# Attention products on four 32-column groups, weights staged in DRAM, looks at low bits on GpSimd

## The chip, the cores and the metric

The program runs on the eight cores of one Trainium2 chip. Each core has its own 512 queries; all work of a core is independent of the others. The metric is the device time in microseconds of the slowest core. Engines: TensorE (PE; its weight loads PEld), VectorE (DVE), ScalarE (ACT), GpSimd (POOL), SyncE (SP, here a DMA queue).

## What is computed

One post-norm transformer layer on x of shape 2 x 2048 x 256, 16 heads of 16 features, with a covariance-like score and a ternary-weight feed-forward network of width 1024. Cut to what matters:

```python
qc, kc = q - q.mean(-1), k - k.mean(-1)              # q, k, v = x @ Wq, x @ Wk, x @ Wv, by head
scores = einsum(qc, kc) / D + q_var[:, None] * k_var[None, :] / D
x = layernorm(x + (softmax(scores) @ v) @ Wo)
h = silu(lin(x, w1)) * lin(x, w2)
h = gelu(lin(h, h1)); h = gelu(lin(h, h2))
x = layernorm(x + lin(h, w3))                        # lin(x, w) = (x @ w.T) * s
```

## The kernel before

**Scores.** Each q and k row is split into three bf16 parts. A head's score is one product over stacked part rows: 18 rows (16 features, one variance row, one edge row) for each pairing of parts, 108 rows for all six pairings. They lie in SBUF tiles Q and K, one for each side of a head pair; `SLOTS` = 3 pairs are resident. Blocks of rows are loaded from DRAM (`q_rows`, `k_rows`) where the parts were stored.

**Two products of the same scores.** A *row product* (L893) puts 128 queries on partitions and 512 keys along the free axis; VectorE reduces it (L714) to the maximum of each query. It takes only the three heavy pairings, 54 rows, which lie at row 0 for side 0 and at row 64 for side 1. A *unit* is two row products; there are 128. In pairs 0 to 2 both products of a unit are of one side, in pairs 3 to 7 one of each side. Maxima are written back as rows of Q by SP (L408). A *column product* (L911) puts 128 keys on partitions and 512 queries along the free axis, over all 108 or 118 rows (side 1 has a gap of ten rows of zeros), so that Exp on ScalarE (L608) needs no bias. A *weighted sum* (L922) multiplies four Exp tiles with V, each on its own 32 partitions of one PSUM bank.

**Order of the work.** The loop over g has 64 steps: four column products, their Exps, and the weighted sum of the step before. Row products run ahead by a table, `UNITS_BEFORE`: 14 units before the first column product, then at least half a unit per column product, until all 128 are out at step 52 (`TAIL`). In the tail, small fp32 products fill the places between column products: turns (L938), which bring the summed heads to query rows, and transposes (L946). Each engine has its queue in program order; semaphores link them. ps_row has two halves, one unit each; ps_col has three banks.

**Weights.** GpSimd moves the 22 chunks (512 KB each) of the feed-forward weights from DRAM to `w_stage` (L532) and from there to `weights` (L472). A look at the low 16 bits of every weight decides whether plain fp32r products are exact: 24 half chunks on ScalarE between Exps (L618), ten chunks on VectorE after its last reduction (L752). The flag goes through one DMA and is read by TensorE before the feed-forward network.

**The start.** The fourteen items of q and k parts are made by ScalarE (high), VectorE (rest), ScalarE or GpSimd (mid) and VectorE (low), and SP stores them.

## Time and profile before

| | us |
|---|---|
| runs of the kernel, median (lowest to highest) | 357.17 (355.99 to 372.77) |
| the profiled execution's own time | 358.78 |
| its span, slowest core (core 5) | 357.0 |
| spans of the eight cores | 351.8 to 357.0 |
| TensorE busy | 332.6 (93%) |
| VectorE busy | 227.4 (64%) |
| ScalarE busy | 220.1 (62%) |
| GpSimd busy | 47.8 (13%) |

A busy share is an average over stages with different limits. The stages of core 5 are: the start up to 61.38 us, attention with row products up to 216.70, the attention tail up to the last weighted sum at 256.81, and projection, norm and feed-forward network up to 357.0.

### The profile page before, as it was taken

The numbers are of one execution on the slowest core, as the hardware profiler recorded it, in microseconds if no ns is written. First come the engines' busy times: TensorE is split into PE (matmuls) and PEld (weight loads), VectorE is DVE, ScalarE is ACT, GpSimd is POOL, SyncE is SP. The second block draws the span as 40 slices with busy tenths as digits, with TensorE's granted clock in tenths as the row PEclk, the third lists the DMA queues.
The fourth block names the chain that finished last, engine by engine and source line by source line (L and its number), as shares of the span: only waits on it lengthen the run. The fifth ranks groups of instructions, "written<-read, shape, count | busy, mean of one in ns | idle before, by whom it ended". The sixth has DMA issues, their size and how long they took to land.

```text
span 357.0 us, 4663 instructions; the slowest of 8 cores (351.8 to 357.0 us)
## 1 busy us (share of the span) xinstructions
PE 332.6 (93%) x1713; PEld 154.4 (43%) x1713; DVE 227.4 (64%) x310; ACT 220.1 (62%) x434; POOL 47.8 (13%) x88
## 2 busy tenths in 40 slices
PE   6997998999999999999989999999978999999994
PEld 3354245322212222222222222453466888888884
DVE  3662699788888898888878888862154731121225
ACT  1662132566667878888978898878765652423343
POOL 7026106301111211112111111100000000000000
PEclk9999599999999999999999999999999999999998
DMA  7645434287665566675667745610000000000001
GB/s 184 215 140 138 156 119 114 50 233 205 192 198 147 170 192 160 217 199 147 205 162 233 229 123 161 194 59 0 3 4 2 0 2 0 1 0 2 0 0 61
DMA packets 22471, 41.19 MB, mean 115 GB/s; under 512 B 7672, under 2 KB 13600, under 8 KB 22446
## 3 DMA queue, kind: packets, MB, share of 16 engines
q0 software_dynamic: 7200, 23.98, 22.8%
q1 hardware_dynamic: 15246, 16.87, 16.3%
q8 instruction: 16, 0.26, 0.3%
q14 instruction: 9, 0.07, 0.1%
HBM read 24.32 MB, written 4.95 MB: 82 GB/s over the span
## 4 chain that ended last, share of the span: by engine, by line
PE 72%; DVE 10%; ACT 7%; DMA 6%; issue 3%; SPq 2%; ACTq 0%; DVEq 0%
PE ps_row L1047 20%; PE ps_sum L922 16%; PE ps_col L911 14%; PE ps_row L893 11%; DVE part_max L714 6%; PE ps_col L845 4%; ACT probs L608 3%; PE ps_row L938 2%; DMA Q<-q_rows 2%; DMA x_in<-in_x_keys 2%; PE ps_col L1047 2%; DVE rest L696 1%; DMA K<-k_rows 1%; PE ps_col L870 1%; DVE stage L705 1%
## 5 line engine op out<-in xcount | busy, mean ns | idle before, releaser
L714 DVE TENSOR_REDUCE part_max<-ps_row 128x2 f32<-128x1024 f32 x128 | 150.8, 1219 | 34.7 <-PE ps_row L893 34.2
L608 ACT ACTIVATE probs<-ps_col 128x512 f32<-128x512 f32 x256 | 137.3, 601 | 41.5 <-PE ps_col L911 40.2
L911 PE MATMUL ps_col<-Q,K 108*128 108x512 bf16 (+1 forms) x256 | 81.0, 384 | 0.9 <-ACT V L574 0.7
L922 PE MATMUL ps_sum<-probs,V 128*17 128x512 f32 x512 | 67.4, 598 | 3.9 <-ACT probs L608 3.9
L893 PE MATMUL ps_row<-K,Q 54*128 54x512 bf16 x256 | 61.4, 403 | 7.4 <-DVE part_max L714 4.2
L1047 PE MATMUL ps_row<-hid,weights 128*128 128x512 f32 x256 | 58.8, 391 | 0.0
L911 PEld LDWEIGHTS ps_col<-Q,K 108*128 108x128 bf16 (+1 forms) x256 | 21.3, 104 | 75.6 <-ACT probs L608 54.7
L1047 PEld LDWEIGHTS ps_row<-hid,weights 128*128 128x128 f32 x256 | 48.1, 188 | 10.5
L805 DVE TENSOR_TENSOR hid<-raw,hid 128x512 fp32r<-128x512 f32 x24 | 16.5, 689 | 47.4 <-ACT hid L667 47.3
L893 PEld LDWEIGHTS ps_row<-K,Q 54*128 54x128 bf16 x256 | 16.7, 113 | 55.1 <-issue 34.1
L666 ACT ACTIVATE raw<-ps_row,scale 128x512 f32<-128x512 f32 x16 | 11.0, 689 | 36.8 <-PE ps_row L1047 36.8
L532 POOL DMA_DIRECT2D w_stage<-in_ffn_h x16 | 8.4, 528 | 104.6 <-DMA weights<-w_stage 104.6
L845 PE MATMUL ps_col<-x_in,w_c 128*128 128x512 f32 x28 | 18.2, 800 | 2.3 <-DMA x_in<-in_x_keys 2.3
L558 ACT ACTIVATE sq<-ps_col 128x512 f32<-128x512 f32 x7 | 4.2, 597 | 23.5 <-PE ps_col L845 23.4
L922 PEld LDWEIGHTS ps_sum<-probs,V 128*17 128x17 f32 x512 | 8.6, 95 | 21.3 <-ACT probs L608 13.9
L870 PE MATMUL ps_col<-w_in,x_in 128*128 128x256 f32 x64 | 15.7, 389 | 0.0
L618 ACT ACTIVATE low_junk<-weights 128x512 bf16<-128x512 uint16 x24 | 15.3, 636 | 0.0
L870 PEld LDWEIGHTS ps_col<-w_in,x_in 128*128 128x128 f32 x64 | 11.7, 190 | 5.9 <-issue 3.5
L1047 PE MATMUL ps_row<-x1T,weights 128*128 128x512 f32 x56 | 13.0, 391 | 0.0
L472 POOL DMA_DIRECT2D weights<-w_stage x22 | 11.6, 528 | 9.8 <-DMA w_stage<-in_ffn_w 9.8
L574 ACT ACTIVATE V<-ps_col 128x512 f32<-128x512 f32 x8 | 4.8, 595 | 12.4 <-PE ps_col L870 12.4
L1047 PEld LDWEIGHTS ps_row<-x1T,weights 128*128 128x128 f32 x56 | 10.5, 188 | 2.3
(106 smaller groups left out, 249.5 us busy)
## 6 DMA issues: line engine op xcount, KB each, us to landing
weights<-w_stage POOLq DMA_DIRECT2D x22, 512.0 KB, 6.3
w_stage<-in_ffn_h POOLq DMA_DIRECT2D x16, 512.0 KB, 5.2
K<-k_rows SPq DMA_DIRECT2D x16, 216.0 KB
k_rows<-stage SPq DMA_DIRECT2D x8, 384.0 KB, 3.1
w_stage<-in_ffn_w POOLq DMA_DIRECT2D x6, 512.0 KB, 5.3
K<-k_rows SPq DMA_DIRECT2D x15, 144.0 KB
x_in<-in_x_keys SPq DMA_DIRECT2D x4, 512.0 KB, 8.8
K<-k_rows SPq DMA_DIRECT2D x17, 72.0 KB
```

What stands on the lines that cost most here:

```text
L472: pool.dma_start(weights[n][:, :, :].rearrange("p c o -> p (c o)")[:, lo:lo + CHECK].bitcast(F32), w_stage[i][:, :]).then_inc(w_landed[i], ...
L608: nc.scalar.activation(probs[g % 2][:, e, :], ps_col[(4 * g + e) % CRING][:, :], ACT.Exp).then_inc(exp_done, 1)
L618: nc.scalar.activation(low_junk[:, :], low_half(k // 2, slice(k % 2 * CHECK // 2, (k % 2 + 1) * CHECK // 2)), ACT.Copy, accum_out=low_sum[ ...
L666: nc.scalar.activation(raw[o % RAW][:, :], ring[o % FRING], ACT.Gelu, scale=scale[:, 2 + i, o:o + 1]).then_inc(layer_raw[i], 1)
L714: nc.vector.reduce_max(dst, src, AX_X).then_inc(row_free, 1)
L805: nc.vector.tensor_tensor(dst[:, 1, o, :], raw[o % RAW][:, :], dst[:, 0, o, :].bitcast(F32), ALU.subtract).then_inc(lo_done, 1)
L845: ins = nc.tensor.matmul(piece_bank[("F", f)][:, :], w_c[w][:, kc, tile * P:(tile + 1) * P], x_in[:, c, kc, :], start=(kc == 0), stop=(kc ...
L870: ins = nc.tensor.matmul(piece_bank[("V", v)][:, j * E:(j + 1) * E], x_in[:, c, kc, first + j * P:first + (j + 1) * P], w_in[2][:, kc, :], ...
L893: ins = nc.tensor.matmul(ps_row[:, at:at + BANK], Q[p % SLOTS][side][rows, tile:NQ:QT], K[p % SLOTS][side][rows, c * BANK:(c + 1) * BANK], ...
L911: nc.tensor.matmul(ps_col[k % CRING][:, :], K[p % SLOTS][side][rows, tt * P:(tt + 1) * P], Q[p % SLOTS][side][rows, :], start=True, stop=T ...
L922: ins = nc.tensor.matmul(ps_sum[32 * e:32 * e + VD, :], V[:, tt, 2 * (g // 8) + side, :], probs[g % 2][:, e, :], start=(g == first), stop= ...
L1047: ins = nc.tensor.matmul(dst, *pair(c, r), start=(c == 0 and r == 0), stop=(c == chunks - 1 and r == 1))
```

## The change

- Row products, column products and weighted sums all go to 32-column groups: a 128-column product becomes four of 32 columns with the same moving data (L848 and L865 after; the sum is L878). Row products take all 108 rows. The gap rows and their clearing go, and so does the heavy and light split: a side is three loads (`load_side`).
- Four slots instead of three; 16 units ahead of the first column product; at least 9/16 unit per column product instead of 1/2; all units are out at step 49.
- In the tail a weighted sum is split into two halves of 256 queries, behind the third and the fourth column product.
- Weights go DRAM to DRAM (`w_rows`) to SBUF, three chunks ahead, all issued by GpSimd, which also does all 22 looks: for each half chunk a cast and an addition. The looks on ScalarE and VectorE go; VectorE's wait for the looks (`low_seen`) stands behind its copy of headsT, ahead of the second normalise.
- For the last five items mid and low are both on GpSimd.

```diff
-FIRST_LEAD, LEAD = 14, 8
-SLOTS = 3
+FIRST_LEAD, LEAD = 16, 8
+SLOTS = 4
...
-    _ahead += max([1 / 2] + [(min(unit + 1 + LEAD, UNITS) - _ahead) / (4 * quad - _k) for _, _, unit, quad in MAXIMA if 4 * quad > _k])
+    _ahead += max([9 / 16] + [(min(unit + 1 + LEAD, UNITS) - _ahead) / (4 * quad - _k) for _, _, unit, quad in MAXIMA if 4 * quad > _k])
...
+        def load_side(eng, p, side, q, landed, cols=slice(None)):
+
             dst, own = side_rows(p, side, q)
...
+            for b, parts in enumerate(((2, slice(1, 3), slice(0, 3)) if q else (0, slice(0, 2), slice(0, 3)))):
+                eng.dma_start(dst[BLOCKS[b]:BLOCKS[b + 1], cols], own[:, parts, cols]).then_inc(landed, DMA)
...
+            def stage_chunk(m):
+
+                n, lo = chunks[m]
+                if m >= W_RING:
+                    chunk_landed(pool, m - W_RING)
+                pool.dma_start(w_rows[m], t["w"][n].rearrange("p c o -> p (c o)")[:, lo:lo + CHECK]).then_inc(w_staged[m % W_RING], DMA)
+
+            def load_chunk(m):
+                pool.wait_ge(w_staged[m % W_RING], (m // W_RING + 1) * DMA)
+                pool.dma_start(chunk_view(m).bitcast(F32), w_rows[m]).then_inc(w_landed[m % W_RING], DMA)
+
+            def look(m):
+
+                chunk_landed(pool, m)
+                for half in range(2):
+                    part = slice(half * CHECK // 2, (half + 1) * CHECK // 2)
+                    pool.wait_ge(low_seen, 4 * m + 2 * half + 1)
+                    nc.gpsimd.tensor_copy(low_bits[:, :], chunk_view(m)[:, part].bitcast(U16)[:, ::2]).then_inc(low_seen, 1)
+                    pool.wait_ge(low_seen, 4 * m + 2 * half + 2)
+                    nc.gpsimd.tensor_tensor(low_sums[:, :], low_sums[:, :], low_bits[:, :], ALU.add).then_inc(low_seen, 1)
...
+            load_queries(0)
+            load_queries(1)
+            for m in range(EARLY_CHUNKS):
+                stage_chunk(m)
+            for s in range(FIRST_ITEMS, len(ITEMS)):
                 mid(s)
...
+                low(s)
             load_queries(2)
...
+            load_queries(3)
+            wait_stored(pool, range(len(ITEMS)))
+            nc.gpsimd.memset(low_sums[:, :], 0.0).then_inc(low_seen, 1)
+            for m in range(len(chunks)):
+                load_chunk(m)
+                if m + EARLY_CHUNKS < len(chunks):
+                    stage_chunk(m + EARLY_CHUNKS)
+                if m >= 2:
+                    look(m - 2)
...
+            dve.wait_ge(low_seen, 4 * len(chunks) + 1)
+            nc.vector.reduce_max(worst_low[:, :], low_sums[:, :], AX_X).then_inc(worst_made, 1)
             dve.wait_ge(worst_landed, DMA)
...
-                    ins = nc.tensor.matmul(ps_row[:, at:at + BANK], Q[p % SLOTS][side][rows, tile:NQ:QT],
-                                           K[p % SLOTS][side][rows, c * BANK:(c + 1) * BANK], start=True, stop=True)
+                    for quarter in range(0, P, 32):
+                        queries = slice(tile + QT * quarter, min(tile + QT * (quarter + 32), NQ), QT)
+                        ins = nc.tensor.matmul(ps_row[quarter:quarter + 32, at:at + BANK], Q[p % SLOTS][side][0:ROWS, queries],
+                                               K[p % SLOTS][side][0:ROWS, c * BANK:(c + 1) * BANK], start=True, stop=True)
...
-                nc.tensor.matmul(ps_col[k % CRING][:, :], K[p % SLOTS][side][rows, tt * P:(tt + 1) * P], Q[p % SLOTS][side][rows, :],
-                                 start=True, stop=True).then_inc(col_ready, 1)
...
+                for quarter in range(0, P, 32):
+                    ins = nc.tensor.matmul(ps_col[k % CRING][quarter:quarter + 32, :],
+                                           K[p % SLOTS][side][0:ROWS, tt * P + quarter:tt * P + quarter + 32],
+                                           Q[p % SLOTS][side][0:ROWS, :], start=True, stop=True)
+                ins.then_inc(col_ready, 1)
...
-                    if e == 2:
+                    if e == 2 and g - 1 == SUMS[SUM_AT[g - 1]][1]:
                         sum_keys(g - 1)
+                    elif e == 2:
+                        sum_keys(g - 1, slice(0, BANK // 2), True)
+                    elif e == 3 and g - 1 != SUMS[SUM_AT[g - 1]][1]:
+                        sum_keys(g - 1, slice(BANK // 2, BANK))
```

How TensorE's queue moves, in the first attention stage, about one step and a half of pairs 3 and above. Before:

```order
L911 MATMUL ps_col<-Q_83,K_89 128x512 x2
L893 MATMUL ps_row<-K_87,Q_81 128x512
L893 MATMUL ps_row<-K_88,Q_82 128x512
L922 MATMUL ps_sum<-probs_94,V 17x512 x4
L911 MATMUL ps_col<-Q_84,K_90 128x512 x2
L893 MATMUL ps_row<-K_87,Q_81 128x512
L893 MATMUL ps_row<-K_88,Q_82 128x512
```

After, at a place with two units behind a pair of column products:

```order
L878 MATMUL ps_sum<-probs_94,V 17x512 x4
L865 MATMUL ps_col<-Q_84,K_92 32x512 x8
L848 MATMUL ps_row<-K_85,Q_77 32x512 x4
L848 MATMUL ps_row<-K_86,Q_78 32x512 x4
L848 MATMUL ps_row<-K_87,Q_79 32x512 x4
L848 MATMUL ps_row<-K_88,Q_80 32x512 x4
L865 MATMUL ps_col<-Q_83,K_91 32x512 x8
L848 MATMUL ps_row<-K_87,Q_79 32x512 x4
L848 MATMUL ps_row<-K_88,Q_80 32x512 x4
L878 MATMUL ps_sum<-probs_95,V 17x512 x4
```

Each instruction has become four of 32 columns, and the unit rate has gone from one to 9/8 behind each pair of column products.

TensorE in the tail, one step with turns (names as above; acc holds a finished weighted sum). Before:

```order
L911 MATMUL ps_col<-Q_83,K_89 128x512
L938 MATMUL ps_row<-group_sum,acc_102 128x34 x2
L911 MATMUL ps_col<-Q_84,K_90 128x512
L922 MATMUL ps_sum<-probs_94,V 17x512 x4
L911 MATMUL ps_col<-Q_84,K_90 128x512
L938 MATMUL ps_row<-group_sum,acc_102 128x34
```

After:

```order
L895 MATMUL ps_row<-group_sum,acc_103 128x34 x2
L865 MATMUL ps_col<-Q_83,K_91 32x512 x4
L895 MATMUL ps_row<-group_sum,acc_103 128x34
L865 MATMUL ps_col<-Q_83,K_91 32x512 x4
L895 MATMUL ps_row<-group_sum,acc_103 128x34
L865 MATMUL ps_col<-Q_84,K_92 32x512 x4
L878 MATMUL ps_sum<-probs_94,V 17x256 x4
L865 MATMUL ps_col<-Q_84,K_92 32x512 x4
L878 MATMUL ps_sum<-probs_94,V 17x256 x4
```

The turns keep their 128 columns and now stand between products of 32 columns; the sum comes in two halves.

GpSimd's queue per chunk of weights. Before:

```order
L532 DMA w_stage_74<-in_ffn_w 128x1024 [waits w_landed0]
L472 DMA weights_69<-w_stage_75 128x1024 [waits w_staged1]
```

After:

```order
L438 DMA weights1_69<-w_rows 128x1024 [waits w_staged2]
L434 DMA w_rows<-in_ffn_h1 128x1024 [waits w_landed2]
L446 CAST low_bits_117<-weights0_68 128x512 [waits low_seen,w_landed0]
L448 TENSOR_TENSOR low_sums_116<-low_sums_116,low_bits_117 128x512 [waits low_seen]
L446 CAST low_bits_117<-weights0_68 128x512 [waits low_seen]
L448 TENSOR_TENSOR low_sums_116<-low_sums_116,low_bits_117 128x512 [waits low_seen]
```

The load of a chunk now stands behind the look at an earlier one, and the staging behind the landing of the load just issued.

## Rows read from the trace of the kernel before

**Rows 1.** The page's costliest groups: busy, mean ns | idle before, releaser.
```profile
L714 DVE TENSOR_REDUCE part_max<-ps_row 128x2 f32<-128x1024 f32 x128 | 150.8, 1219 | 34.7 <-PE ps_row L893 34.2
```

**Rows 2.** Spans and mean clock, the slowest core and the fastest.
```profile
core 5: 357.0 us, clock 0.983
...
core 7: 351.8 us, clock 0.991
```

**Rows 3.** Busy time by stage, core 5: length, engines with instructions, clock, DMA share, GB/s.
```profile
61.38:216.70 155.32, 147.48 (x822) 35.76 (x826) 131.57 (x137) 120.09 (x248) 23.34 (x44) 1.00 0.62 178
216.70:256.81 40.11, 38.97 (x272) 17.42 (x272) 21.80 (x31) 33.52 (x67) 2.62 (x5) 1.00 0.27 86
256.81:357.00 100.19, 91.51 (x453) 75.05 (x453) 35.04 (x88) 44.35 (x81) 0.00 (x0) 0.99 0.02 6
230.00:240.00 10.00, 10.00 (x83) 6.21 (x84) 8.28 (x9) 8.32 (x16) 0.53 (x1) 1.00 0.31 106
```

**Rows 4.** Timeline of one early step: start, length, instructions, idle before.
```profile
102.40 4.62 DVE L714 TENSOR_REDUCE part_max<-ps_row 128x2 f32<-128x1024 f32 x4
102.49 0.13 PEld L922 LDWEIGHTS ps_sum<-probs,V 128*17 128x17 f32 x8 [0.41 <-ACT probs L608]
102.49 1.05 PE L922 MATMUL ps_sum<-probs,V 128*17 128x512 f32 x8
...
103.47 0.61 PE L911 MATMUL ps_col<-Q,K 108*128 108x512 bf16 x2
...
104.01 0.62 PE L893 MATMUL ps_row<-K,Q 54*128 54x512 bf16 x2
...
104.56 0.61 PE L911 MATMUL ps_col<-Q,K 118*128 118x512 bf16 x2
```

**Rows 5.** Timeline of a later step, pairs 3 and above.
```profile
195.45 0.41 PE L893 MATMUL ps_row<-K,Q 54*128 54x512 bf16 x2
...
195.80 0.61 PE L911 MATMUL ps_col<-Q,K 108*128 108x512 bf16 x2
...
196.93 3.22 ACT L608 ACTIVATE probs<-ps_col 128x512 f32<-128x512 f32 x6
```

**Rows 6.** Timeline of the tail and of its end.
```profile
248.11 0.39 PE L911 MATMUL ps_col<-Q,K 118*128 118x512 bf16 x1
...
248.34 0.53 PE L938 MATMUL ps_row<-group_sum,acc 128*128 128x34 f32 x4
...
248.71 0.38 PE L911 MATMUL ps_col<-Q,K 108*128 108x512 bf16 x1
...
256.31 0.31 DVE L759 RECIPROCAL rden<-ps_row 128x24 f32<-128x24 f32 x1 [8.84 <-PE ps_row L938]
...
256.81 1.05 PE L922 MATMUL ps_sum<-probs,V 128*17 128x512 f32 x8 [0.54 <-ACT probs L608]
...
257.80 1.13 PE L952 MATMUL ps_col<-wo,headsT 128*128 128x256 f32 x4
258.76 0.97 PE L938 MATMUL ps_row<-group_sum,acc_last 128*128 128x34 f32 x8
```

**Rows 7.** Timeline of GpSimd: a cast, the last staging, its landing.
```profile
60.26 0.61 POOL L494 CAST stage<-rest 128x512 bf16<-128x512 f32 x1 [2.19 <-DVE rest L696]
...
226.20 0.53 POOL L532 DMA_DIRECT2D w_stage<-in_ffn_w  x1 [5.36 <-DMA weights<-w_stage]
...
231.33 0.53 POOL L472 DMA_DIRECT2D weights<-w_stage  x1 [4.08 <-DMA w_stage<-in_ffn_w]
```

**Rows 8.** DMA issues of the page: count, KB each, median us to landing.
```profile
weights<-w_stage POOLq DMA_DIRECT2D x22, 512.0 KB, 6.3
w_stage<-in_ffn_h POOLq DMA_DIRECT2D x16, 512.0 KB, 5.2
...
k_rows<-stage SPq DMA_DIRECT2D x8, 384.0 KB, 3.1
```

**Rows 9.** Timeline of the start: the first row products.
```profile
33.95 1.54 PE L893 MATMUL ps_row<-K,Q 54*128 54x512 bf16 x4 [2.29 <-DMA K<-k_rows]
```

More of the change, by code:

```diff
@@ L111 @@
 TURN_SLOT = {}
+MAX_QUAD = [next(g for g in range(QUADS + 1) if UNITS_BEFORE[4 * g] > unit) for _, _, unit, _ in MAXIMA]
 _first = [(g, e) for g in range(TAIL, QUADS - 6) for e in (0, 1, 3) if (g, e) >= (TAIL, 2)]
@@ L152 @@
 CHECK = 1024
-W_STAGE = 2
-LOOKS = 12
-LOOK_AT = {48 + 7 * k: k for k in range(2 * LOOKS)}
+W_RING = 3
+EARLY_CHUNKS = 3
 def build_layer(nc, t):
@@ L444, in _ @@
             for n in range(2, len(MAXIMA)):
-                while p < PAIRS - SLOTS and 8 * (p + 1) < MAXIMA[n][3] - LEAD // 2:
+                while p < PAIRS - SLOTS and 8 * (p + 1) <= MAX_QUAD[n]:
                     sp.wait_ge(exp_done, 32 * (p + 1))
-                    load_pair(sp, p + SLOTS)
+                    for side in range(2):
+                        load_side(sp, p + SLOTS, side, False, k_landed[p % SLOTS])
+                        load_side(sp, p + SLOTS, side, True, q_landed[p % SLOTS])
                     p += 1
@@ new lines, in mid, with low @@
+            def mid(s):
+                rows = item_rows(s)
+                pool.wait_ge(rest_made, s + 1)
+                if s > FIRST_ITEMS:
+                    pool.wait_ge(lo_made, s)
+                pool.wait_ge(stored[s - STAGE], store_count(s - STAGE) * DMA)
+                nc.gpsimd.tensor_copy(stage[s % STAGE][rows, 1, :], rest[s % 2][rows, :]).then_inc(pool_mid, 1)
+            def low(s):
+                rows = item_rows(s)
+                pool.wait_ge(pool_mid, s - FIRST_ITEMS + 1)
+                nc.gpsimd.tensor_tensor(stage[s % STAGE][rows, 2, :], rest[s % 2][rows, :], stage[s % STAGE][rows, 1, :],
+                                        ALU.subtract).then_inc(lo_made, 1)
@@ L475, in _, with load_queries @@
+            def load_queries(p):
+                for side in range(2):
+                    load_side(pool, p, side, True, q_first if p == 0 and side == 0 else first_q[p])
+            nc.gpsimd.memset(V[:, :, :, D:VD], 1.0).then_inc(eps_set, 1)
+            pool.wait_ge(eps_set, 1)
+            nc.gpsimd.memset(eps[:, :], EPS).then_inc(eps_set, 1)
+            pool.wait_ge(eps_set, 2)
             edge_k, edge_q = K[SLOTS - 1][0][0:HT, :], Q[SLOTS - 1][0][0:HT, :]
@@ L478, in _ @@
             pool.wait_ge(edge_set, 2)
+            pool.wait_ge(x_landed[0], DMA)
             for tile in range(2):
@@ L508, in _ @@
-            for s in range(HALF_ITEMS, FIRST_ITEMS - 1):
-                mid(s)
             wait_stored(pool, Q_ITEMS)
             pool.wait_ge(edge_stored, 4 * DMA)
-            load_heavy(pool, 0, 0, True, q_first)
-            mid(FIRST_ITEMS - 1)
-            load_heavy(pool, 0, 1, True, first_q_heavy[0])
-            for side in range(2):
-                load_light(pool, 0, side, True, first_q_light[0])
-            pool.wait_ge(pool_mid, FIRST_ITEMS - HALF_ITEMS)
-            for i in range(1, SLOTS):
-                clear_gap(i)
@@ L591, in _ @@
             copy_v(0)
-            for s in range(HALF_ITEMS, FIRST_ITEMS):
-                high(s)
-            for v in range(1, 4):
-                copy_v(v)
+            high(HALF_ITEMS)
+            high(HALF_ITEMS + 1)
+            mid(HALF_ITEMS)
+            mid(HALF_ITEMS + 1)
+            high(FIRST_ITEMS - 1)
+            copy_v(1)
+            mid(FIRST_ITEMS - 1)
+            copy_v(2)
+            copy_v(3)
             for s in range(FIRST_ITEMS, LAST_ITEM):
@@ L921, in sum_keys @@
                 for e, (side, tt) in enumerate(quad_steps(g)):
-                    ins = nc.tensor.matmul(ps_sum[32 * e:32 * e + VD, :], V[:, tt, 2 * (g // 8) + side, :], probs[g % 2][:, e, :],
-                                           start=(g == first), stop=(g == last))
-                ins.then_inc(pv_done, 1)
+                    ins = nc.tensor.matmul(ps_sum[32 * e:32 * e + VD, queries], V[:, tt, 2 * (g // 8) + side, :], probs[g % 2][:, e, queries],
+                                           start=(g == first), stop=(g == last and not more))
+                if not more:
+                    ins.then_inc(pv_done, 1)
             def turn(n, j):
@@ L980, in _ @@
             values(3)
-            for f in range(FIRST_F, FIRST_F + KC):
+            feature(FIRST_F)
+            rows(2)
+            for f in range(FIRST_F + 1, FIRST_F + KC):
                 feature(f)
@@ L1087, in ffn @@
                             layer_lo[1], j == 0).then_inc(down_made, 1)
-            for m in range(len(chunks) - W_STAGE, len(chunks)):
+            for m in range(len(chunks) - W_RING, len(chunks)):
                 chunk_landed(pe, m)
```

203 lines of the change are left out of this document (53 added, 150 removed).

## The prediction

> **What bounds the kernel now.** I read the cores first [rows 2]: the slowest, core 5, takes 357.0 us against 351.8 for core 7, and its mean clock is a little lower. The profiled execution took 358.78 us, 1.8 more than that span; it lies 1.6 over the median of the runs shown (357.17). Then the stages [rows 3], cut at the first column product (61.38), at the weighted sum of step 48 (216.70) and at the last weighted sum (256.81). "Step" is one pass of g: four column products, four Exps, one weighted sum. In the first attention stage TensorE is busy 147.5 of 155.3 us and VectorE 131.6; in the tail TensorE 39.0 of 40.1. The others wait for TensorE: VectorE's reductions (L714) sat 34.2 us behind row products [rows 1]. After 256.81 come 100.2 us that the change leaves alone but for one wait.
>
> What TensorE does with its time is in the timeline [rows 4]. A weighted sum starts at 102.49 and the next column product at 103.47: 0.98 us. Its eight products run four at a time on 32-column groups, two rounds of 0.427, 0.853 in all. A pair of column products takes 0.54 (103.47 to 104.01), a pair of row products of one unit 0.55 (104.01 to 104.56). At the granted clock of 1.00 [rows 3], the 2.4 GHz level, 512 columns are 0.213 us; I take 0.2155 from start to start (a column product at 248.11 lets the next instruction start at 248.34 [rows 6]). Thus **each change between kinds of product costs 0.10 to 0.13 us**, and a step of the first pairs has five. The Trainium skill, TensorEngine Tiling (Array Packing), Key Properties, says that changing the tiling mode drains the engine; the rows agree, with 0.1 us each.
>
> **The first 49 steps.** After the change all three kinds use four 32-column groups. Per step, four column products, 2.25 units and a sum: 4 x 0.2155 + 2.25 x 2 x 0.2155 + 0.853 = 2.69 us, if four 32-column bf16 products side by side take what one 128-column product does. The nearest row says yes: in [rows 4] eight weight loads are issued within 0.13 us and the four groups stream together; there the later weights were loaded while earlier products of the same rows were in flight. A unit of pairs 3 to 7 now costs more: its two sides ran side by side (195.45 to 195.80 for both, 0.35 with the change of mode [rows 5]) and now take 0.43 one after the other. So the late steps gain less (2.73 now, at 2 units) than the early ones (3.1 to 4.0). TensorE's floor for 49 steps: 196 column products and 112 units of two, 420 x 0.2155 = 90.5, and 49 x 0.853 = 41.8, together 132.3 us, against 155.3 now.
>
> That floor is not reached, because **VectorE is the next thing late**. It reduces the same units: four in 4.62 us [rows 4], 1.155 each, so 112 need 129.4, and with the small maxima its load is the 131.6 that [rows 3] shows already. Two engines, each full for 132 us, linked by two PSUM halves, cannot both run without waiting. The order now puts one unit behind each pair of column products and two behind every eighth pair. At that place the second unit needs the half whose product started 0.86 us earlier, which VectorE frees 1.9 us after that start (product 0.43, about 0.2 until it begins, 1.22 for itself): TensorE, there at 1.29, waits 0.6, and the next unit up to 0.5 more. That is about 1.1 us in four steps, 13.5 in 49. I take 146 us: 9 less than now. Bounds: 132.3 without any wait; 155 if the saved changes of mode all become waits for VectorE. ScalarE has 4 x 0.537 = 2.15 us of Exps a step (six in 3.22 [rows 5]) and hides; losing its 24 looks at low bits (0.6 + 0.2 each) frees nothing on the path.
>
> **The tail, 15 steps.** Here the change costs. The turns (L938) stand between column products. Today both are 128 columns wide and follow each other without a gap: 248.11 column, 248.34 four instructions that make two turns, 248.71 column [rows 6]. Now each stretch of turns or transposes lies between 32-column products: a change of mode in (0.1), the first fp32 weight load uncovered (0.1: after the sum of 256.81, four 256-column products take from 257.80 to 258.76, 0.96 for 0.85 of streaming), and a change back (0.1). There are 39 such stretches in the 15 steps. Sum: 14 steps x (4 x 0.2155 + 0.853) = 24.0, 39 x 0.30 = 11.7, 44 turns and transposes x 0.16 = 7.0, and step 58, which has none, at ScalarE's 2.15: 44.9 us, against 40.1 now. That is 4.8 given back. If 32-column and 128-column modes cost nothing to change, it is 11.7 less; no row supports it. Halving the weighted sum into two sets of queries moves the same streaming.
>
> **The start.** The Q and K blocks come whole (three loads) where the first row product needed two. It waited 2.3 us for K at 33.95 [rows 9]. GpSimd's queue now issues twelve Q loads and three DRAM-to-DRAM stagings before its first cast, SP stores item 6 and no longer item 7 before the first K load. The three stagings of 512 KB can sit in front of K for some us; VectorE loses five subtractions (to GpSimd) and gains two units before the first column product. I set the sum at +0.5 us and bound it by -3 and +5: the half-speed stretch that core 5 had there is in the second bound and its absence in the first. Two units more before the first column product are in this; the 112 above are the rest.
>
> Sum: -9.3 + 4.8 + 0.5 = **-4 us**, a span of 353, an execution of 354.8, and 353 to 354 against the median of the runs. I say 354.
>
> **GpSimd's chain, which must hide.** It now stages, loads and looks. Per chunk: load issue and landing L, stage issue 0.53 [rows 7], then a look of four operations, two casts and two two-input additions; the next load is issued only behind the look. The cast is 0.61 [rows 7]. No row has a two-input GpSimd operation: between one cast (0.61) and two (1.22, it reads twice as much); I take 1.22, so a look is 3.8 us with its waits, and 2.5 at least. L: 3.1 (384 KB stores [rows 8]) to 5.2 (the 512 KB loads, which today fly with a second 512 KB [rows 8]); the load issued at 226.20 was in at 231.33 with another beside it [rows 7]. I take 4.3. The chain starts when the last mid, two times six Q loads and the stores are through, about 67 us; 19 x (4.3 + 0.53) + 1.6 + 22 x 3.8 = 177, so it ends at 244. VectorE needs it before the second normalise (256.31 now [rows 6], 252 then), with 3.5 us for maximum, DMA and flag: 248 is the deadline. It hides by 4 us, no more. The Trainium skill, GPSIMD Engine Reference, section 3.1, gives about 2.6 cycles an element for a two-input add; an estimate by that page is 1.1 to 1.3 us, the upper end, and no run here shows it.
>
> **Rivals.**
> A. *TensorE is fed too slowly* (slower). A step now has 68 column and row instructions and 16 of the sum: 84 in 2.7 us, one each 32 ns, and 27 ns in a run of row products. The densest ten us of the trace have 167 instructions, 60 ns each [rows 3], so nothing long shows such a rate; for it speaks only the short burst of eight loads in 0.13 us [rows 4]. It decides from 27 ns an instruction. At 35 ns a product set takes 0.28: 420 x 0.065 = 27 us, of which some 8 replace waits for VectorE, and 5 more in the tail: 377. At 31 ns, 365. In the same direction lies a rule of the Trainium skill, TensorE: Matmul & The Clock Gate, Part 3: a weight load overlaps products in flight only when the row groups differ, and here they never do. By it each set of four would wait for its loads. Those last 0.1 us by [rows 4], so 420 x 0.1 = 42 us and 391 in all; the same rows speak against it, since the later loads there ended long before the first products did, and it has 0.02 of A's chance. Chance of A 0.20.
> B. *The looks end late* (slower). L = 5.2 gives 261, L = 6.3 (the median of today's moves) 282. Each us past 248 is a us of the span, and TensorE, idle by then, restarts at half clock, some 3 us: 368 to 390. For: a deadline only 4 us off and K loads on the same DMA engines. Against: a chunk now flies mostly alone. Chance 0.16.
> C. *VectorE's waits stay small*, and both floors are nearly met: 136 instead of 146, with L at its low end: 344. For: its load is no higher than now. Chance 0.15.
> D. *The start slips* by the stagings, 4 us and one more stretch at half clock: 360. Chance 0.07.
> The forecast has 0.42.
>
> **The numbers.** Forecast 354, its own range 347 to 361. A reaches 365 to 377 and more, B 360 and up, C 340 to 347. The range that leaves out a tenth on each side is 343 to 375. A measurement tells 2% here, 350 and 364. Faster: C and a quarter of the forecast, 0.25; slower: A, B and little of D, 0.34; the rest 0.41.
>
> **What would show it.** Right: steps of the first stage near 2.6 us with one of 3.5 in four, row products waiting for VectorE; column pairs 0.43 apart with no gap at the sums; tail steps of 3.0 us; the look's last addition before 248. Wrong: sets of four products more than 0.23 apart (A); the flag's maximum after 250 and TensorE idle behind turn 10 (B); first column product after 64 us (D). It would also be wrong if four 32-column bf16 streams cannot be read at full rate at once, which no row of bf16 shows.

## The result, and the profile after

The changed kernel is slower: 382.39 us median of 4 runs (379.50 to 387.38) against 364.92 for the kernel before on the same occasion; the ratio of the runs is **1.070, with a 95% interval of 1.055 to 1.084**. (The chip sometimes slows one die in a run, in either kernel; every comparison here leaves such runs and such cores out, so that its ratio need not be that of two medians.) The prediction was 354 us, range 343 to 375. The profiled execution took 383.6 us.

The cores first, as in [rows 2]: core 1 is the slowest, but all are slow, so the cause is in the program.

```profile
core 0: 373.0 us, clock 0.966
core 1: 381.8 us, clock 0.960
```

The stages of core 1: first attention stage, tail, the rest, and then the first 17.45 us of that rest. Columns as in [rows 3]: length, PE, PEld, DVE, ACT and POOL busy with their instructions, granted clock, DMA share, GB/s.

```profile
64.76:214.26 149.50, 142.14 (x2086) 54.33 (x2082) 136.10 (x140) 106.31 (x203) 66.19 (x88) 1.00 0.53 155
214.26:259.29 45.03, 44.45 (x553) 22.90 (x545) 4.09 (x11) 35.93 (x64) 26.59 (x33) 1.00 0.42 119
259.29:381.80 122.51, 95.32 (x454) 77.43 (x453) 36.40 (x91) 44.33 (x81) 16.28 (x19) 0.92 0.04 14
259.29:276.74 17.45, 2.11 (x13) 0.81 (x12) 0.00 (x0) 2.08 (x3) 16.28 (x19) 0.69 0.19 60
```

I cut both kernels at the first column product, at the first column product of step 49, and at the last weighted sum. Before, core 5, those are at 61.38, 215.39 and 256.81 (the first stage of [rows 3] ends at the sum inside step 49, 1.3 us later). The forecasts are as they were given, on the cut of [rows 3]; on this cut the same times, 146 and 44.9, are -8.0 and +3.5, with the same sum.

| us | before | after | difference | forecast |
|---|---|---|---|---|
| start | 61.4 | 64.8 | +3.4 | +0.5 |
| 49 steps | 154.0 | 149.5 | -4.5 | -9.3 |
| tail | 41.4 | 45.0 | +3.6 | +4.8 |
| after the last sum | 100.2 | 122.5 | +22.3 | 0 |
| span | 357.0 | 381.8 | +24.8 | -4 |

Up to the last sum the change gains or loses little. The 22 us lie behind it, where GpSimd is busy 16.28 of 17.45 us and TensorE 2.11. The page's chain that ended last, by engine and by line, and the costliest groups that answer to [rows 1] and to this place:

```profile
POOL 29%; PE 28%; issue 24%; DMA 11%; DVE 3%; ACT 2%; SPq 1%; POOLq 0%; ACTq 0%
...
L448 POOL TENSOR_TENSOR low_sums<-low_sums,low_bits 128x512 f32<-128x512 f32 x44 | 56.0, 1272 | 3.6
...
L446 POOL CAST low_bits<-weights 128x512 f32<-128x512 uint16 x44 | 27.1, 616 | 1.7
...
L895 PE MATMUL ps_row<-group_sum,acc_own 128*128 128x34 f32 x8 | 1.9, 405 | 19.5 <-DVE heads L714 19.5
...
L723 DVE TENSOR_REDUCE worst_low<-low_sums 128x1 int32<-128x512 f32 x1 | 0.7, 686 | 28.4 <-POOL low_sums L448 28.4
```

An engine with 35% busy time sets the end. The timeline where it does so: GpSimd's last addition, VectorE's maximum and DMA, the normalise, and the first product that had waited for it.

```profile
275.48 1.26 POOL L448 TENSOR_TENSOR low_sums<-low_sums,low_bits 128x512 f32<-128x512 f32 x1
276.77 0.69 DVE L723 TENSOR_REDUCE worst_low<-low_sums 128x1 int32<-128x512 f32 x1 [28.38 <-POOL low_sums L448]
...
279.44 0.27 DVE L725 TENSOR_REDUCE flag<-worst_row 1x1 int32<-1x128 int32 x1 [1.98 <-DMA worst_row<-worst_low]
279.64 0.28 DVE L711 RECIPROCAL rden<-ps_row 128x24 f32<-128x24 f32 x1
...
280.86 1.89 PE L895 MATMUL ps_row<-group_sum,acc_own 128*128 128x34 f32 x8 [19.46 <-DVE heads L714]
```

And one period of GpSimd's chain, with the sum of what it waited for in the whole run (view of waits: us in total, times, longest):

```profile
126.68 0.54 POOL L434 DMA_DIRECT2D w_rows<-in_ffn_h  x1 [6.41 <-DMA weights<-w_rows]
127.21 0.62 POOL L446 CAST low_bits<-weights 128x512 f32<-128x512 uint16 x1
127.92 1.28 POOL L448 TENSOR_TENSOR low_sums<-low_sums,low_bits 128x512 f32<-128x512 f32 x1
129.27 0.61 POOL L446 CAST low_bits<-weights 128x512 f32<-128x512 uint16 x1
129.96 1.29 POOL L448 TENSOR_TENSOR low_sums<-low_sums,low_bits 128x512 f32<-128x512 f32 x1
131.19 0.56 POOL L438 DMA_DIRECT2D weights<-w_rows  x1
```
```profile
POOL w_rows L434 <- DMA weights<-w_rows: 97.6, 19, 11.0
```

The wait at L434 is for the chunk whose load was issued only just ahead of it: nothing of the flight is covered, and the look stands behind. The chain starts at 68.6 us. Per chunk it takes the load's issue 0.56, the landing 97.6 / 19 = 5.14, the next staging's issue 0.53, and a look of 4.0 (127.21 to 131.19): 68.6 + 19 x 6.23 + 22 x 4.0 + 1.7 for three more issues = 276.7, and the last addition ends at 276.7. From there to the end are 105.1 us.

### The profile page after: what moved, and what is told of

It is laid out like the page before. It is cut to its first block, busy times and chain, and to the rows that moved or that the text cites. A ratio compares the mean times of both kernels' runs of the same rounds, so it can differ in the third digit from the quotient of the medians.

```text
span 381.8 us, 7960 instructions; the slowest of 8 cores (373.0 to 381.8 us)
## 1 busy us (share of the span) xinstructions
PE 335.2 (88%) x3353; PEld 181.0 (47%) x3353; DVE 213.9 (56%) x294; ACT 210.4 (55%) x389; POOL 134.6 (35%) x179
## 4 chain that ended last, share of the span: by engine, by line
POOL 29%; PE 28%; issue 24%; DMA 11%; DVE 3%; ACT 2%; SPq 1%; POOLq 0%; ACTq 0%
PE ps_row L1010 19%; POOL low_sums L448 14%; POOL low_bits L446 7%; DMA weights<-w_rows 5%; POOL w_rows L434 3%; PE ps_col L799 2%; POOL weights L438 2%; DMA K<-k_rows 2%; DMA k_rows<-stage 2%; DMA x_in<-in_x_keys 2%; PE ps_col L1010 1%; POOL Q L328 1%; PE ps_row L848 1%; PE ps_col L824 1%; DVE rest L657 1%
## 5 line engine op out<-in xcount | busy, mean ns | idle before, releaser
L672 DVE TENSOR_REDUCE part_max<-ps_row 128x2 f32<-128x1024 f32 x128 | 150.3, 1219 | 23.5 <-PE ps_row L848 23.5
L848 PE MATMUL ps_row<-K,Q 108*32 108x512 bf16 x1024 | 77.0, 387 | 14.2 <-DMA K<-k_rows 8.2
L865 PE MATMUL ps_col<-Q,K 108*32 108x512 bf16 x1024 | 84.0, 382 | 0.6 <-ACT probs L576 0.6
L878 PE MATMUL ps_sum<-probs,V 128*17 128x512 f32 (+1 forms) x616 | 68.6, 520 | 1.4 <-ACT probs L576 1.4
L448 POOL TENSOR_TENSOR low_sums<-low_sums,low_bits 128x512 f32<-128x512 f32 x44 | 56.0, 1272 | 3.6
L865 PEld LDWEIGHTS ps_col<-Q,K 108*32 108x32 bf16 x1024 | 27.2, 95 | 54.3 <-ACT probs L576 37.5
L848 PEld LDWEIGHTS ps_row<-K,Q 108*32 108x32 bf16 x1024 | 26.9, 110 | 47.9 <-DVE part_max L672 21.0
L434 POOL DMA_DIRECT2D w_rows<-in_ffn_h x16 | 8.6, 536 | 83.1 <-DMA weights<-w_rows 83.1
L627 ACT ACTIVATE raw<-ps_row,scale 128x512 f32<-128x512 f32 x16 | 11.0, 690 | 37.7 <-PE ps_row L1010 37.7
L446 POOL CAST low_bits<-weights 128x512 f32<-128x512 uint16 x44 | 27.1, 616 | 1.7
L878 PEld LDWEIGHTS ps_sum<-probs,V 128*17 128x17 f32 x616 | 16.5, 97 | 17.0 <-ACT acc L545 4.2
L328 POOL DMA_DIRECT2D Q<-q_rows x24 | 13.8, 730 | 13.4 <-DMA q_rows<-stage 13.4
```

The lines of the kernel that those rows point to most:

```text
L328: eng.dma_start(dst[BLOCKS[b]:BLOCKS[b + 1], cols], own[:, parts, cols]).then_inc(landed, DMA)
L434: pool.dma_start(w_rows[m], t["w"][n].rearrange("p c o -> p (c o)")[:, lo:lo + CHECK]).then_inc(w_staged[m % W_RING], DMA)
L446: nc.gpsimd.tensor_copy(low_bits[:, :], chunk_view(m)[:, part].bitcast(U16)[:, ::2]).then_inc(low_seen, 1)
L448: nc.gpsimd.tensor_tensor(low_sums[:, :], low_sums[:, :], low_bits[:, :], ALU.add).then_inc(low_seen, 1)
L672: nc.vector.reduce_max(dst, src, AX_X).then_inc(row_free, 1)
L848: ins = nc.tensor.matmul(ps_row[quarter:quarter + 32, at:at + BANK], Q[p % SLOTS][side][0:ROWS, queries], K[p % SLOTS][side][0:ROWS, c * B ...
```

## The experiments

**Leaving the looks out.** The kernel does no look; the sums that they would fill stay at the zeros of the clearing, so the flag always says "exact".

```diff
                 load_chunk(m)
                 if m + EARLY_CHUNKS < len(chunks):
                     stage_chunk(m + EARLY_CHUNKS)
-                if m >= 2:
-                    look(m - 2)
-            look(len(chunks) - 2)
-            look(len(chunks) - 1)
...
-            dve.wait_ge(low_seen, 4 * len(chunks) + 1)
+            dve.wait_ge(low_seen, 1)
```

> The changed kernel without the 22 looks on GpSimd; the sum that the flag is taken from stays at its zeros, so the low bits are not looked at. Staging, loads, products and order are as changed. Theory (the looks end late and hold the second normalise): GpSimd's chain shrinks by 22 x 4.0 = 88 us and ends near 190; nothing waits for it, TensorE goes from the last weighted sum straight on, and the span is first column 64.8 + 194.5 to the last weighted sum + 100.2 = 359 to 360, execution 361. Rival (TensorE fed too slowly, or clock): no more than 5 us come off, above 375.

Measured: 364.98 us in one execution. The slowest core, 5, has its last sum at 261.2 and its end at 363.2, 102.0 behind it, where the changed kernel had 122.5. The 49 steps take 149.5 to 151.6 on the eight cores, the tail 45.0 on all. The transfers alone end in time: the last load is issued at 217.1, later than the 190 expected for the chain, since each landing was waited for 6.5 us (122.8 in 19) where the changed kernel waited 5.1. What is left over the kernel before is the start and the tail.

**The look ahead of the wait.** Same operations, same transfers, one position moved: GpSimd looks at chunk m - 2 while chunk m flies, and only then waits for it.

```diff
                 load_chunk(m)
-                if m + EARLY_CHUNKS < len(chunks):
-                    stage_chunk(m + EARLY_CHUNKS)
                 if m >= 2:
                     look(m - 2)
+                if m + EARLY_CHUNKS < len(chunks):
+                    stage_chunk(m + EARLY_CHUNKS)
```

> The changed kernel with one line moved: the look at chunk m-2 stands between the issue of load m and the staging of m+3, which waits for that load. All looks are made. Theory (landing and look add up, 5.7 + 0.5 + 4.0 per chunk): now only the larger counts, 5.7 + 0.5 or so, 19 x 6.3 = 120 us and five looks behind the loop, and the chain ends near 69 + 120 + 12 = 200; time as without looks, 361. Rival (GpSimd's looks slow VectorE or the DMA queue itself): first attention stage longer than without looks, by 2 us or more.

Measured: 366.42 and 367.12 us, cores 360.4 to 364.6. All 44 additions are there (1274 ns each); on core 0 the last one ends at 237.45 (230 to 240 on the eight cores) where core 1 of the changed kernel had 276.74, and the wait for landings has shrunk:

```profile
POOL w_rows L434 <- DMA weights<-w_rows: 58.4, 19, 12.7
```

The span fell by 17.2 us. What cost them was not the work of the looks but its place in the queue, behind a wait that it could have covered; this kernel is as fast as the one with no looks at all, within about 2 us.

Two things came out otherwise than expected. The chain ends at 237 and not near 200: a load, its look, the rest of the flight and the next staging add up to 0.56 + 4.0 + 58.4 / 19 + 0.53 = 8.2 us instead of 6.3. A load is now issued right behind a staging, as with the looks left out, and its landing takes 7 to 7.6 us with the issue, against 5.7 where a look stood between the two; whether it is the staging that slows it was not tested by itself. And the rival of a longer first stage came true beside the theory: 150.3 to 155.5 us, with a median of 153, against 149.5 to 151.6 without looks. Which of GpSimd's looks or the denser moves does that was not parted.

**The early stagings later.** On top of the last kernel, the three stagings of the start go behind GpSimd's mid and low parts.

```diff
-            for m in range(EARLY_CHUNKS):
-                stage_chunk(m)
             for s in range(FIRST_ITEMS, len(ITEMS)):
                 mid(s)
...
                 low(s)
+            for m in range(EARLY_CHUNKS):
+                stage_chunk(m)
             load_queries(2)
```

> As the one before, and the three early stagings go behind the five mids and lows of GpSimd instead of ahead. Theory (1.5 MB of staging fills the DMA engines at 30 to 37 us and delays the stores of K parts and so the second half of the first K block): the 7.5 us wait at unit 4 falls to 2 or less, TensorE keeps its clock, first column product at 58 to 60 instead of 64.8, time 355 to 357. Rival (the K block is late for its own three loads and the order of stores): first column stays at 63 to 65, time 361.

This one is read from the traces. In the changed kernel, core 1, the second half of K came late. The three stagings go out at 30.10; the stores of k rows issued from 28.59 on had to land before SP could issue the K load, at 36.94, and TensorE stood still and then ran at half clock (the last row: 40 to 50 us, clock 0.54, the level of 1.2 GHz; the row above it, 30 to 40 us, has the DMA engines busy 0.91 of the time). The timeline of the three queues, and the two rows by window:

```profile
29.21 1.44 SPq L356 DMA_DIRECT2D k_rows<-stage  x2
...
30.10 2.05 POOL L434 DMA_DIRECT2D w_rows<-in_ffn_w  x3
...
36.94 4.22 SPq L328 DMA_DIRECT2D K<-k_rows  x6
...
45.46 1.90 PE L848 MATMUL ps_row<-K,Q 108*32 108x512 bf16 x16 [7.49 <-DMA K<-k_rows]
```
```profile
30.00:40.00 10.00, 7.29 (x43) 2.31 (x42) 6.59 (x7) 3.44 (x7) 5.77 (x9) 1.00 0.91 169
40.00:50.00 10.00, 4.54 (x19) 1.64 (x20) 2.36 (x2) 0.00 (x0) 1.65 (x2) 0.54 0.78 258
```

With the stagings later the same row product waits 0.33 us on core 3, the slowest, and the first column product comes at 53.3 to 57.7 us on the eight cores instead of 62.4 to 65.3. But the times were 365.95 and 364.85 instead of the 355 to 357 expected, little won. Step 8 now waits for its row maxima:

```profile
39.16 0.63 PE L848 MATMUL ps_row<-K,Q 108*32 108x512 bf16 x8 [0.33 <-DMA K<-k_rows]
...
60.83 10.25 SPq L328 DMA_DIRECT2D K<-k_rows  x12
...
75.32 7.85 SPq L369 DMA_DIRECT2D Q<-max_part  x4
...
90.11 1.04 PE L865 MATMUL ps_col<-Q,K 108*32 108x512 bf16 x8 [7.66 <-DMA Q<-max_part]
```

In SP's queue twelve K loads (two slots, the second not needed for long) and six loads of constants stand ahead of the small DMAs of maxima. The row at 75.32 joins four of them, and its 7.85 us are not time of issuing: the two for step 8 are issued at 75.32 and 76.48, and the other two, for later steps, wait 4.0 us for VectorE and go out at 81.75 and 82.67. VectorE had the maxima of step 8 ready at 70.9. They lost 4.4 us in the queue, and then landed only at 83.4 and 90.1, 8.1 and 13.6 us after their issues, while the constants issued ahead of them landed at 76 to 90 us. In the changed kernel the same maxima landed at 90.3, 0.4 us before step 8 began (90.65): the late start had hidden this. The 49 steps take 155.4 to 162.4, with a stretch at half clock.

**A wide tail.** On top of that kernel, from step 49 on column products have 128 columns again, and a weighted sum is not split.

```diff
+                step = P if g >= TAIL else 32
-                for quarter in range(0, P, 32):
+                for quarter in range(0, P, step):
...
-                    if e == 2 and g - 1 == SUMS[SUM_AT[g - 1]][1]:
+                    if e == 2:
```

> As the one before, and from step 49 on column products are one of 128 columns again and the weighted sum is not halved. Theory (39 changes of mode around turns and transposes): the 15 tail steps fall from 45 to 37 or 40 us, time 349 to 352. Rival (the tail is bound by the Exps and turns themselves): 44 to 45 us, time as the one before.

Measured: ratio to before 1.004 (0.999 to 1.008), with times of 358.92 to 362.93 us. The tail is 38.2 us on every core, 6.8 less, within the 37 to 40 expected; the time is not (349 to 352), since the wait at step 8 stays (10.9 us in two on the slowest core). Two neighbouring column products with one turn between, in the changed kernel and then here:

```profile
229.85 0.40 PE L865 MATMUL ps_col<-Q,K 108*32 108x512 bf16 x4
230.18 0.40 PE L895 MATMUL ps_row<-group_sum,acc 128*128 128x17 f32 x2
230.51 0.40 PE L865 MATMUL ps_col<-Q,K 108*32 108x512 bf16 x4
```
```profile
240.05 0.39 PE L866 MATMUL ps_col<-Q,K 108*128 108x512 bf16 x1
240.28 0.29 PE L896 MATMUL ps_row<-group_sum,acc 128*128 128x17 f32 x2
240.42 0.38 PE L866 MATMUL ps_col<-Q,K 108*128 108x512 bf16 x1
```

From column to column 0.66 against 0.37 us: a stretch between narrow products costs 0.29, and 39 stretches cost 11.3. The unsplit sum gives about 0.23 a step back to the changes of mode around it (column to sum 0.32 at 241.13, sum to column 0.99, against 0.21 and 0.86), 3.5 in 15 steps. That leaves 7.8, of which 6.8 are measured.

**SP's order.** On top of the wide tail, the loads for slot 3 go behind the maxima of step 8, and the constants behind three more.

```diff
-            load_keys(3)
-            for dst, name in (... constants ...):
-                sp.dma_start(dst, ...).then_inc(late_landed, DMA)
...
                 store_max(n)
+                if n == 2:
+                    load_keys(3)
+                if n == 5:
+                    for dst, name in (... constants ...):
+                        sp.dma_start(dst, ...).then_inc(late_landed, DMA)
```

> The wide-tail kernel with SP's queue re-ordered: the K block of pair 3 goes behind the third write-back of maxima and the six late constants behind the sixth, instead of ahead of the third. Theory (the write-backs of maxima for step 8 stand behind 12 K loads and the constants; four tiny DMAs took 7.9 us to issue and TensorE waited 8 us at step 8): the stall at 82 to 90 us goes, steps up to 49 take 149 to 150 us instead of 154 to 163, time 351 to 353. Rival (the chunk loads and the three stagings, now at the same time, fill the DMA engines and hold the write-backs): a wait of 4 us or more stays at step 8, time 356 or more.

Measured: 352.38 and 352.54 us, ratio **0.986 (0.981 to 0.991)**, the first kernel that beats the one before, by less than 2%. On cores 4 to 7 the 49 steps take 150.4 to 152.8 us instead of 157.1 to 160.9 on the same cores of the last kernel, and on core 4 the longest wait for maxima is 1.7 us. There the maxima of step 8 are issued at 70.11 and 70.69, as soon as they are ready, and land 5.6 and 7.6 us later.

**Units placed one by one.** The same kernel, but a unit may stand behind every column product, not only behind every second, and the sum goes behind the third.

```diff
-                for half in range(2):
-                    for e in (2 * half, 2 * half + 1):
-                        column(g, e)
-                    for _ in range(UNITS_BEFORE[4 * g + 2 * half], UNITS_BEFORE[4 * g + 2 * half + 2]):
+                for e in range(4):
+                    column(g, e)
+                    for _ in range(UNITS_BEFORE[4 * g + e], UNITS_BEFORE[4 * g + e + 1]):
...
-                    if half == 0 and g:
+                    if e == 2 and g:
```

> As the one before, and in the first 49 steps each column product is followed by the units that the table has due there, one at a time, and the weighted sum stands behind the third column product. Theory (the coupling of TensorE and VectorE over two PSUM halves costs about 13 us over the floor of 132): the 49 steps fall to 141 to 144 us, time 345 to 348. Rival (VectorE's load alone sets the pace): 148 to 150 as before.

Measured: 349.74 and 347.09 us. The 49 steps take 144.8 to 147.1 us on five cores and 149.8 to 154.6 on the other three; 141 to 144 were expected. On cores 4, 5 and 6 that is 5.3 to 5.7 us less than before this edit. Placing the units and moving the sum were not parted. The tail takes 37.7. On core 1 the looks end at 239.2, and TensorE waits 3.2 us for the normalise behind them: even in this order the chain hides with nothing to spare on some cores.

**128 columns for both score products.** The kernel of "SP's order" with row and column products of 128 columns over the same 108 rows; only the sums use four groups.

```diff
-                    for quarter in range(0, P, 32):
-                        ins = nc.tensor.matmul(ps_row[quarter:quarter + 32, ...], Q[...][side][0:ROWS, queries], ...)
+                    ins = nc.tensor.matmul(ps_row[:, at:at + BANK], Q[...][side][0:ROWS, tile:NQ:QT], ...)
...
-                step = P if g >= TAIL else 32
+                step = P
```

> As e5_sp_order, but row and column products are single ones of 128 columns over the same 108 rows everywhere; only the weighted sums use 32-column groups. Theory (0.1 us for each change of mode, two changes a step, partly hidden by TensorE's waits for VectorE): 49 steps take 149 + 49 x 0.2 less what the waits absorb, 152 to 157 us, time 354 to 359. Rival (four groups of 32 columns save nothing that a 128-column product would not have, because VectorE sets the pace): 149 to 151, time as e5_sp_order.

Measured: ratio 1.010 (1.006 to 1.014) to before, so 1.010 / 0.986 = 1.024 to the kernel with narrow products. The 49 steps take 159.1 to 162.4 us against 150.4 to 152.8, more than the 152 to 157 expected. A sum and what stands around it in both (the changed kernel, then this one; where the narrow kernel has x8, two sets of four, the wide one has x2, two products):

```profile
172.93 0.60 PE L848 MATMUL ps_row<-K,Q 108*32 108x512 bf16 x8
173.36 1.03 PE L878 MATMUL ps_sum<-probs,V 128*17 128x512 f32 x8
174.22 0.61 PE L865 MATMUL ps_col<-Q,K 108*32 108x512 bf16 x8
174.65 0.60 PE L848 MATMUL ps_row<-K,Q 108*32 108x512 bf16 x8
175.74 0.63 PE L848 MATMUL ps_row<-K,Q 108*32 108x512 bf16 x8 [0.48 <-DVE part_max L672]
```
```profile
149.71 1.05 PE L879 MATMUL ps_sum<-probs,V 128*17 128x512 f32 x8
150.69 0.61 PE L866 MATMUL ps_col<-Q,K 108*128 108x512 bf16 x2
...
152.57 0.62 PE L848 MATMUL ps_row<-K,Q 108*128 108x512 bf16 x2
153.12 1.05 PE L879 MATMUL ps_sum<-probs,V 128*17 128x512 f32 x8
```

Rows to sum take 0.43 against 0.55, sum to column 0.86 against 0.98: the way into the sum's groups and out of them is 0.2 us dearer in a step. From a column pair to a row pair both take 0.43 to 0.44 in most steps: products of 128 columns that both have 108 rows follow each other without the 0.1 us that the kernel before paid between 108 and 54 rows (0.54 [rows 4]). Core by core (4 to 7) this stage is 6.4 to 8.8 us longer. That is what the narrow groups are for, and the change needs them: with wide products over 108 rows the stage is also longer than in the kernel before (153.2 to 154.0 us), whose late units cost 0.34 a pair and here 0.43.

**Even units, SP's queue as the change had it.** The kernel of "units placed one by one" with SP's two edits taken back, to part the last two gains.

```diff
                     for _ in range(UNITS_BEFORE[4 * g + e], UNITS_BEFORE[4 * g + e + 1]):
...
+            load_keys(3)
+            for dst, name in (... constants ...):
...
-                if n == 2:
-                    load_keys(3)
-                if n == 5:
-                    ...
```

> The wide-tail kernel with the even placing of units alone, SP's queue as changed. Theory: the even placing takes off 5 us of the steps that follow the stall at step 8, and the stall of 8 us stays on some cores; steps to 49 take 150 to 156 us. Rival: the stall goes too, since the units and so the maxima are ready earlier.

Measured: 354.6 us, 49 steps 152.6 to 158.3, with a stretch at half clock between 83 and 96 us on all cores: the wait at step 8 stays (the longest is 3.7 us on core 5, 6.6 on core 0) until SP's order is mended. The 5 to 7.5 us between it and the kernel with both edits fit the 6 us between "a wide tail" and "SP's order" (1.004 - 0.986 of 358), so the two gains seem to add, which one execution does not settle.

**The best kernel again.** The kernel of "units placed one by one", unchanged, for an interval.

> The kernel of e6_even_units once more, unchanged, for an interval. Its two undisturbed executions were 347.09 and 349.74 against 356.7 to 358.6 of the kernel before, a ratio near 0.974. I expect 346 to 350 and a ratio of 0.965 to 0.98, the looks' last addition before 245 us and the last weighted sum at 240 to 250 us. If the ratio is above 0.985 the two executions were lucky ones, and placing the units one by one gives nothing beyond e5_sp_order.

Measured: 349.19 us median of 7 runs, ratio **0.975 (0.971 to 0.979)**. A core in its middle, 5, by stage; GpSimd's last addition ends at 234.7 on the slowest core:

```profile
55.40:202.30 146.90, 141.09 (x2087) 54.98 (x2080) 138.52 (x140) 109.86 (x205) 90.45 (x117) 1.00 0.66 192
202.30:240.00 37.70, 36.94 (x271) 17.46 (x268) 5.03 (x15) 32.31 (x63) 21.07 (x25) 1.00 0.25 72
240.00:340.70 100.70, 93.04 (x453) 75.30 (x453) 35.06 (x88) 44.43 (x81) 0.00 (x0) 0.99 0.02 6
```

On core 5, TensorE and VectorE are both busy 94 to 96% of the first stage. The slowest core still loses 3.3 us to one wait for maxima and a stretch at half clock at 70 us.

**The best kernel with the look order put back.** One position is moved, the other way.

```diff
                 load_chunk(m)
+                if m + EARLY_CHUNKS < len(chunks):
+                    stage_chunk(m + EARLY_CHUNKS)
                 if m >= 2:
                     look(m - 2)
-                if m + EARLY_CHUNKS < len(chunks):
-                    stage_chunk(m + EARLY_CHUNKS)
```

> The same kernel with one thing put back as the change had it: the staging of chunk m + 3, and with it the wait for the landing of chunk m, ahead of the look at chunk m - 2. If the serial chain was what cost the changed kernel its 20 us, this chain ends at 68.6 + 19 x (5.7 + 0.53) + 22 x 4.0 + 1.7 = 277 us here too, whatever TensorE's order, and the end follows 105 us later: 382 us of span on the slowest core, 30 to 36 us over e9_best_again, since attention now ends earlier and the looks do not. If the chain was instead lengthened by the changed kernel's own order on the other engines, it ends before 262 us here and the span is under 368.

Measured: 385.05 us, span 383.2; the execution is 36.5 over the last kernel's profiled one (348.51). GpSimd's waits, and VectorE's and TensorE's longest, on core 1:

```profile
POOL w_rows L436 <- DMA weights<-w_rows: 100.4, 19, 9.4
```
```profile
278.14 0.69 DVE L725 TENSOR_REDUCE worst_low<-low_sums 128x1 int32<-128x512 f32 x1 [47.10 <-POOL low_sums L450]
```
```profile
PE ps_row L898 <- DVE heads L716: 39.5, 1, 39.5
```

The chain's sum gave 277 and 382 ahead of the run; measured 278.1 and 383.2. Attention ends 19 us earlier than in the changed kernel (240.6 against 259.3) and the looks do not: the chain runs by its own clock, and all that is gained on TensorE becomes waiting for it. That is the cause, shown from both sides.

## Why the prediction was wrong

**The step that failed** is GpSimd's chain: "It hides by 4 us, no more", with L = 4.3 and a look of 3.8, ending at 244. The structure was right (serial, one flight and one look per chunk; a start at 67, measured 68.6; the deadline; VectorE's wait in front of the normalise). L was mis-sized: issue and landing took 0.56 + 5.14 = 5.7 us, +27 us in 19 periods; the look took 4.0 with its waits, +4; the start +2. Together 244 becomes 276.7. This is **rival B**, which had 0.16 and "L = 5.2 gives 261, L = 6.3 282": the measured L lies between, and so does the end. The rows that it could have been read from were there: the 512 KB moves have medians of 5.2 and 6.3 [rows 8], and the one timed in [rows 7] took 5.1 with its issue (226.20 to 231.33); only a move of 384 KB by another queue was shorter. I took a value near the low end by the argument that a chunk now flies mostly alone. There is something in it: the page's median from issue to landing is now 4.7 us. But the 49 steps still have a DMA share of 0.53, and while one landing was waited for 3.73 us (at 204.43), the longest took 11.0; in a serial chain the mean counts, and it is well over the median. A margin of 4 us on a sum of 19 terms, each uncertain by 1, is no margin: B deserved more than its 0.16. Without the looks the kernel takes 364.98 us, so the misses of the start and the first stage alone leave it inside the stated range of 343 to 375; the chain is what put it outside.

The price past the deadline was right too: TensorE fell to half clock in the wait and restarted at it (granted 0.69 over the 17.45 us of the wait, 0.50 from 276.74 to 286), and after 276.7 the end took 105.1 us where 256.8 had 100.2 behind it.

**The start**, +3.4 against +0.5: rival D's mechanism, stagings in front of the K rows, with a wait of 7.5 us and half clock, within the bounds given (-3 to +5) and past the 64 us that the forecast named as D's sign. The half clock is not what was added: core 5 of the kernel before had such a stretch as well, and the mean from 25 to 60 us is 0.85 in both; the longer wait is. Moving the stagings brings the first column product 7 to 10 us earlier, to 53.3 to 57.7 us where the kernel before has 55.3 to 61.4, so the rest of the change at the start looks like a gain.

**The first 49 steps**, 149.5 us against 146. Right: four 32-column products of 108 rows stream in 0.43 per two sets (174.22 to 174.65), and in the whole stage wherever nothing is waited for, so **rival A is refuted**: 8 instructions in 0.2155 us, 27 ns each. The Trainium skill, TensorE: Matmul & The Clock Gate, Part 3, has in its list of what overlaps that a weight load overlaps products in flight only when the row groups differ; the text above that list also lets a load go ahead when it goes to the background weight buffer. Here all groups have rows 0 to 107, and the sets follow each other at 0.2155 us with their loads hidden, so the measurement decides against the first of these, taken alone.

Right too that VectorE is next: it is busy 136.1 of 149.5, and TensorE waits for it at the second unit of a place with two (0.48 at 175.74). A step without a wait takes 2.61 us and one with two such units 3.7 to 4.0, near the forecast (2.6 and 3.5). The 14 places with two units lose 0.64 to 0.93 us each, 9.6 in all, less than the 1.1 of the forecast; shorter waits elsewhere bring the coupling to 13.9 us, against its 13.5. What the sum left out is 18 products of 128 columns, meant to keep TensorE's clock up, behind the first six column products (`keep_warm`, in the kernel before as well): with the changes of mode around them they cost 3.3 us over the floor of 132.3. That is the size of the miss.

**The tail**, 45.0 against 44.9. The term for a stretch, 0.30, was measured as 0.29. The Trainium skill, TensorEngine Tiling (Array Packing), Key Properties, says that changing the mode drains the engine; the wide tail puts the price of it here at 6.8 us in 15 steps.

**The price of the addition**, 1.27 us for 128x512 f32, where I took 1.22; the Trainium skill, GPSIMD Engine Reference, section 3.1, by which the estimate was 1.1 to 1.3, agrees.

With only GpSimd's order and the stagings mended, the forecast's sign would still not have come out: those kernels stand at 365 us. It took the wide tail and SP's order to show a gain, since a wait at step 8 came up that was in neither the sum nor the rivals.

## What to carry over

In an in-order queue that both moves data and works on it, put the work between the issue of a transfer and the wait for it; the same operations cost 36 us more on the other side of that wait in the fastest kernel, 17 in the changed one. When something must hide, add up its whole chain with the durations that the trace shows for that size of transfer, and count its margin against the number of terms, not against one of them. Use narrow column groups for a whole stage or not at all: each stretch of another shape between them costs 0.3 us, and a faster start can uncover the late DMAs of another queue.

## What was not expected of the hardware

- Four 32-column groups over the same 108 rows stream at one set per 0.2155 us, 8 instructions a set, wherever in the 150 us of the stage nothing else is waited for; no limit by the rate of instructions showed.
- Of wide products, 128 columns over 108 rows, columns and rows follow each other at 0.44 us a pair; the same change between 108 and 54 rows took 0.54 in the kernel before. The 0.1 us belongs to the change of shape, not to the change from one tile to another.
- Two DMAs of maxima, of 1 KB each, landed 8.1 and 13.6 us after their issue on SP behind eighteen others (75.32), where the same two landed in 5.6 and 7.6 us with fewer loads ahead (core 4 of the kernel with SP's order mended, at 70.11). Whether they stand behind the other DMAs or share the engines with them was not parted.
- A load of 512 KB with no other weight move issued beside it was waited for 3.7 us at 204.43, 5.1 in the mean and 11.0 at worst within one execution. What makes the spread, the other cores' moves or the K and Q loads of the own core, was not parted here. Issued right behind a staging, the same load took 7 to 7.6 us with its issue instead of 5.7 in the mean.
